# An eight-step fused block on one core: the projections of tile t+2 moved into the middle of a step, and the expansion of a gate row done in bf16 parts

### What does this kernel compute?

```python
x = x + mlstm(_gn(x), ...)
t = _to_tokens(x)
t = t + causal_attend(_ln_t(t), fc_w, fc_b, score_w)
t = t + ffn(_ln_t(t), ...)

def mlstm(x, ...):
    up = xs @ W_up.T
    x_m, z = (up[..., :INNER], up[..., INNER:])
    x_conv = conv_b + sum((xp[:, k:k + S, :] * conv_w[:, 0, k] for k in range(K)))
    x_act = jax.nn.silu(x_conv)
    q, k = blockwise(x_act, Wq), blockwise(x_act, Wk)
    v = blockwise(x_m, Wv)
    ...
    D = jnp.exp(logD - m)
    Cmat = jnp.einsum('bhid,bhjd->bhij', qh, kh) * D
    norm = jnp.maximum(jnp.abs(Cmat.sum(-1, keepdims=True)), jnp.exp(-m))
    h_cell = jnp.einsum('bhij,bhjd->bhid', Cmat / (norm + EPS), vh)
    ...
    h = (head_norm(h_cell) + skip * x_act) * jax.nn.silu(z)
    return h @ W_down.T

def causal_attend(H, ...):
    e = jnp.einsum('tne,e->tn', jnp.tanh(H @ fc_w.T + fc_b), score_w)
    ...

def ffn(x, ...):
    top_p, top_idx = jax.lax.top_k(softmax(xt @ Wr + br), 2)
    ...
```

### Which lines change?

The x_m projections of tile t+2 (`xm0`, `xm1`) move from the end of a step to the place before z and fc, in TensorE's queue, in ScalarE's and in the ring; `xm` has two buffers for that. The gate row `uq`, spread over rows and columns by products with a 0/1 matrix, is split by VectorE into three bf16 parts, stacked on 96 partitions and multiplied by a bf16 0/1 matrix of 96 rows, where it was an f32 product of 32 rows. The counts of the routing come before `y1` and `down`, and on VectorE `places` and `residual` come before the gate chain. Left out below: the declarations of the buffers and of the matrix, and indices of `xm` that follow from them.

```diff
@@ -73,18 +73,18 @@
     KV = ["k0", "v0", "k1", "v1", "k2", "v2", "k3", "v3"]
     STEP = [("logit", -3), ("hnT", -2),
-            ("st0", 0), ("st1", 0), ("z0", -1), ("z1", -1), ("fc", -2),
+            ("st0", 0), ("st1", 0), ("xm0", 2), ("xm1", 2), ("z0", -1), ("z1", -1), ("fc", -2),
             ("st2", 0), ("st3", 0), ("k0", 1), ("v0", 1), ("score", -2), ("y0", -1),
             ("k1", 1), ("v1", 1), ("k2", 1), ("v2", 1),
-            ("k3", 1), ("v3", 1), ("gateT", 1), ("q0", 1), ("q1", 1), ("y1", -1),
-            ("down0", -1), ("down1", -1), ("count", -3),
-            ("uq0", 1), ("uq1", 1), ("gtok", 1), ("xm0", 2), ("xm1", 2), ("tT", -2)]
+            ("k3", 1), ("v3", 1), ("gateT", 1), ("q0", 1), ("q1", 1), ("count", -3), ("y1", -1),
+            ("down0", -1), ("down1", -1),
+            ("uq0", 1), ("uq1", 1), ("gtok", 1), ("tT", -2)]
     def __init__(self, prologue):
         names = [(n, None) for n in prologue]
         names += [(n, 0) for n in self.FIRST + self.KV + ["gateT", "q0", "q1"]]
+        names += [(n, 1) for n in self.FIRST]
         names += [(n, 0) for n in ("uq0", "uq1", "gtok")]
-        names += [(n, 1) for n in self.FIRST]
         for t in range(T + 3):
...
@@ -195,7 +195,7 @@
         rcar = sb("rcar", [BH, 2])
         cexp2 = [sb(f"cexp{i}", [96, B, P], BF16) for i in range(2)]
-        uq = sb("uq", [BH, P])
+        uq3 = sb("uq3", [96, P])
         gm2 = sb("gm2", [BH, 2, P])
...
@@ -307,6 +307,8 @@
         ya = [buf.rearrange("p (g c) -> p g c", c=C) for buf in ya]
+        uq = uq3[0:BH]
+        uparts = uq3[:, :].bitcast(BF16).rearrange("p (i w) -> p i w", w=2)[:, :, 1]
         parts2 = [g3[:, :, :].bitcast(BF16).rearrange("p k (i w) -> p k i w", w=2)[:, :, :, 1] for g3 in g32]
...
@@ -450,13 +452,15 @@
                 taken(act, t, f"xm{f}")
-                nc.scalar.activation(cacc[:, f], xm[:, f, :, 0:P], ACT.Identity, bias=vecs[:, 0, f:f + 1],
+                act.wait_ge(sem("halo_moved"), 2 * t + f + 1)
+                nc.scalar.activation(cacc[:, f], xm2[t % 2][:, f, :, 0:P], ACT.Identity, bias=vecs[:, 0, f:f + 1],
                                      scale=convw[:, f, 0:1]).then_inc(sem("tap0_done"), 1)
             def xm_copy(t, f):
                 bank, read = arrived(act, t, f"xm{f}")
-                act.wait_ge(sem("halo_moved"), 2 * t + f + 1)
-                nc.scalar.activation(xm[:, f, :, CONV - 1:], bank[:, :].rearrange("p (b i) -> p b i", b=B),
+                if t > 1:
+                    act.wait_ge(sem("halo_moved"), 2 * (t - 1) + f + 1)
+                nc.scalar.activation(xm2[t % 2][:, f, :, CONV - 1:], bank[:, :].rearrange("p (b i) -> p b i", b=B),
                                      ACT.Copy).then_inc(read, 1)
...
@@ -604,10 +608,10 @@
             gate_inputs(0)
             q_copy(0)
+            for f in range(HALVES):
+                xm_copy(1, f)
             gate_exps(0)
             gtok_copy(0)
-            for f in range(HALVES):
-                xm_copy(1, f)
             for f in range(HALVES):
...
@@ -625,6 +629,9 @@
                 if now:
                     exps(t, 2)
+                if two:
+                    for f in range(HALVES):
+                        xm_copy(t + 2, f)
                 if nxt:
...
@@ -668,8 +675,6 @@
                     gtok_copy(t + 1)
                 if two:
-                    for f in range(HALVES):
-                        xm_copy(t + 2, f)
                     for f in range(HALVES):
...
@@ -802,9 +807,9 @@
                 for f in range(HALVES):
                     bank, written = claim(pe, t, f"uq{f}")
-                    pe.wait_ge(sem("uq_ready"), t + 1)
+                    pe.wait_ge(sem("uparts_ready"), t + 1)
                     for b in range(B):
-                        last = mm(bank[:, P * b:P * b + P], spread[:, f, b].rearrange("p h d -> p (h d)"), uq[:, :],
+                        last = mm(bank[:, P * b:P * b + P], spread[:, f, b].rearrange("p h d -> p (h d)"), uparts,
                                   start=True, stop=True)
...
@@ -938,8 +943,8 @@
             gate_rows(0)
             queries(0)
+            up(1, 0, ("xm0", "xm1"))
             gate_cols(0)
-            up(1, 0, ("xm0", "xm1"))
             head(0, 0)
...
@@ -961,6 +966,8 @@
                 if now:
                     values(t, 1)
+                if two:
+                    up(t + 2, 0, ("xm0", "xm1"))
                 if one:
...
@@ -993,6 +1000,8 @@
                 if nxt:
                     queries(t + 1)
+                if last:
+                    counts(t - 3)
                 if one:
...
@@ -1000,15 +1009,11 @@
                 if one:
                     down(t - 1)
-                if last:
-                    counts(t - 3)
                 if now:
                     head(t, 7)
                     values(t, 6)
                 if nxt:
                     gate_cols(t + 1)
-                if two:
-                    up(t + 2, 0, ("xm0", "xm1"))
                 if nxt:
...
@@ -1150,17 +1156,19 @@
                 if t == 0:
-                    v.memset(xm[:, f, :, 0:CONV - 1], 0.0).then_inc(sem("halo_moved"), 1)
+                    v.memset(xm2[0][:, f, :, 0:CONV - 1], 0.0).then_inc(sem("halo_moved"), 1)
                 else:
+                    taken(dve, t - 1, f"xm{f}")
                     dve.wait_ge(sem("conv_done"), 2 * t - 1 + f)
-                    v.tensor_copy(xm[:, f, :, 0:CONV - 1], xm[:, f, :, P:P + CONV - 1]).then_inc(sem("halo_moved"), 1)
+                    v.tensor_copy(xm2[t % 2][:, f, :, 0:CONV - 1], xm2[(t - 1) % 2][:, f, :, P:P + CONV - 1]
+                                  ).then_inc(sem("halo_moved"), 1)
             def conv(t, f):
                 dve.wait_ge(sem("tap0_done"), 2 * t + f + 1)
                 for k in range(1, CONV):
                     if k > 1:
                         dve.wait_ge(sem("tap_done"), (2 * t + f) * (CONV - 2) + k - 1)
-                    v.scalar_tensor_tensor(cacc[:, f], xm[:, f, :, k:k + P], convw[:, f, k:k + 1], cacc[:, f],
+                    v.scalar_tensor_tensor(cacc[:, f], xm2[t % 2][:, f, :, k:k + P], convw[:, f, k:k + 1], cacc[:, f],
                                            ALU.mult, ALU.add
...
@@ -1198,6 +1206,13 @@
                                 ).then_inc(sem("parts_ready"), 1)
+            def gate_cols(t):
+                dve.wait_ge(sem("uq_ready"), t + 1)
+                v.tensor_tensor(uq3[BH:2 * BH], uq3[0:BH], uparts[0:BH], ALU.subtract).then_inc(sem("uparts_half"), 1)
+                dve.wait_ge(sem("uparts_half"), t + 1)
+                v.tensor_tensor(uq3[2 * BH:3 * BH], uq3[BH:2 * BH], uparts[BH:2 * BH], ALU.subtract
+                                ).then_inc(sem("uparts_ready"), 1)
+
             def qprime(t):
...
@@ -1466,18 +1482,19 @@
                 if now:
                     weigh(t, 5)
+                if last:
+                    places(t - 3)
                 if one:
                     gated(t - 1, 1)
                 if late:
                     mix_stats(t - 2)
                 if now:
                     weigh(t, 6)
-                if nxt:
-                    gate(t + 1)
                 if one:
                     residual(t - 1)
-                if last:
-                    places(t - 3)
+                if nxt:
+                    gate(t + 1)
+                    gate_cols(t + 1)
                 if late:
```

More of the change, by code:

```diff
@@ L134, in block_kernel @@
         ofbatch = sb("ofbatch", [96, B], BF16)
-        spread = sb("spread", [BH, HALVES, B, HPH, DH])
+        spread = sb("spread", [96, HALVES, B, HPH, DH], BF16)
         lower8 = sb("lower8", [P, E, E])
@@ L177, in block_kernel @@
         gr = sb("gr", [C, B])
-        xm = sb("xm", [P, HALVES, B, CONV - 1 + P])
+        xm2 = [sb(f"xm{i}", [P, HALVES, B, CONV - 1 + P]) for i in range(2)]
         cacc = sb("cacc", [P, HALVES, B, P])
@@ L775, in qkv @@
                     taken(pe, t, "xm1")
-                xmb = [xm[:, f, b, CONV - 1:] for f in range(HALVES)]
+                xmb = [xm2[t % 2][:, f, b, CONV - 1:] for f in range(HALVES)]
                 xact = xact2[t % 2]
@@ L1090, in _ @@
             chain(v.memset(lcar[:, :], 0.0))
-            chain(v.memset(xm[:, :, :, :], 0.0))
+            for buf in xm2:
+                chain(v.memset(buf[:, :, :, :], 0.0))
             chain(v.memset(vext2[0][:, :, :, :], 1.0))
@@ L1423, in _ @@
             gate(0)
+            gate_cols(0)
             qprime(0)
@@ L1474, in step @@
                     weigh(t, 6)
+                if one:
+                    residual(t - 1)
                 if nxt:
                     gate(t + 1)
-                if one:
-                    residual(t - 1)
-                if last:
-                    places(t - 3)
+                    gate_cols(t + 1)
                 if late:
@@ L1641, in _ @@
             chain(g.memset(spread[:, :, :, :, :], 0.0))
-            for f in range(HALVES):
```

(5 more changed lines are left out.)

### Where does the old version spend its time?

How to read it: one execution, slowest core, us unless ns; L and a number is a source line. 1 busy time by engine, 2 the same in 40 slices (tenths; PEclk the granted TensorE clock), 3 DMA queues, 4 the chain that set the end, 5 groups by cost and what they waited for, 6 DMA issues and landing times.

```text
span 768.4 us, 13391 instructions
## 1 busy us (share of the span) xinstructions
PE 634.5 (83%) x3802; PEld 507.6 (66%) x3803; DVE 429.0 (56%) x1432; ACT 328.9 (43%) x860; POOL 266.8 (35%) x270
## 2 busy tenths in 40 slices
PE   6489999989899899898899989985510999999960
PEld 4357777657667587675667767673310999999960
DVE  6525452555556645746635553557455567767645
ACT  3355345354535244443433533334420555555530
POOL 7010140411411243253244036126554344554440
PEclk9589859999869558978955985656555899999995
DMA  7700000000000000000000000000002122222219
GB/s 169 216 1 1 1 1 0 2 1 1 1 0 1 1 15 15 0 15 15 1 3 15 12 0 19 12 0 29 28 29 70 46 66 64 65 63 64 64 34 325
DMA packets 34578, 28.14 MB, mean 37 GB/s; under 512 B 6824, under 2 KB 30266, under 8 KB 34529
## 3 DMA queue, kind: packets, MB, share of 16 engines
q1 hardware_dynamic: 24288, 16.45, 7.7%
q0 software_dynamic: 4352, 8.47, 3.1%
q10 hardware_dynamic: 5888, 2.62, 1.2%
HBM read 16.36 MB, written 11.67 MB: 36 GB/s over the span
## 4 chain that ended last, share of the span: by engine, by line
PE 57%; DVE 15%; issue 8%; DMA 7%; POOL 5%; ACT 2%; DVEq 2%; SPq 2%; POOLq 0%; ACTq 0%
PE pS L831 9%; PE pO L850 8%; PE pG L769 7%; PE pO L1050 4%; POOL expert_rows L1706 3%; PE pO L841 2%; PE pG L807 2%; DVE cacc L1163 2%; PE pS L1037 2%; PE pG L779 2%; PE pA L824 2%; PE pA L825 2%; PE pA L827 2%; PE pA L1037 2%; DMA expert_out<-yT,vext 2%
## 5 line engine op out<-in xcount | busy, mean ns | idle before, releaser
L831 PEld LDWEIGHTS pS<-qT,xact 32*128 32x128 f32 x512 | 74.4, 219 | 34.5 <-issue 32.4
L1215 DVE TENSOR_TENSOR PT<-pS,D 128x512 f32<-128x512 f32 x64 | 44.0, 687 | 85.8 <-ACT D L536 63.0
L831 PE MATMUL pS<-qT,xact 32*128 32x128 f32 x512 | 88.6, 321 | 0.0
L1698 POOL TENSOR_TENSOR var<-var,mhalf 128x16 f32<-128x16 f32 x16 | 49.2, 3077 | 99.2 <-DVE var L1247 99.2
L850 PEld LDWEIGHTS pO<-vext,PT 128*128 128x128 f32 x512 | 78.5, 233 | 6.2 <-issue 2.2
L850 PE MATMUL pO<-vext,PT 128*128 128x33 f32 x512 | 81.2, 310 | 1.5 <-DVE PT L1215 1.5
L1706 POOL DMA_INDIRECT expert_rows<-xrow,slot x64 | 65.0, 1016 | 24.3 <-issue 17.4
L536 ACT ACTIVATE D<-pA 128x512 f32<-128x512 f32 x64 | 38.0, 594 | 79.4 <-PE pA L827 77.8
L1692 POOL TENSOR_TENSOR KVm<-KV,headmask 128x1056 f32<-128x1056 f32 x7 | 16.9, 2417 | 142.6 <-PE pO L841 142.6
L769 PE MATMUL pG<-xT,wupT 128*128 128x512 f32 x64 | 58.0, 1061 | 7.4 <-DVE decay L1208 3.8
L692 ACT ACTIVATE sz<-pA,b1f 128x128 f32<-128x128 f32 x144 | 41.0, 368 | 31.0 <-PE pA L1037 31.0
(11 more groups left out here) (321 smaller groups left out, 1407.7 us busy)
## 6 DMA issues: line engine op xcount, KB each, us to landing
vs<-expert_rows SPq DMA_DIRECT2D x36, 65.0 KB
vext<-expert_rows SPq DMA_DIRECT2D x36, 65.0 KB
x_tok<-in_x SPq DMA_DIRECT2D x8, 256.0 KB, 5.9
w<-in_L_ffn_W SPq DMA_DIRECT2D x1, 2048.0 KB, 10.3
w<-in_L_ffn_W SPq DMA_DIRECT2D x8, 256.0 KB, 6.8
xT<-expert_out SPq DMA_DIRECT2D x4, 512.0 KB, 5.5
out<-x_tok ACTq DMA_DIRECT2D x8, 256.0 KB, 6.0
expert_rows<-xrow,slot POOLq DMA_INDIRECT x64, 2.3
```

The lines of the kernel that those rows point to most:

```text
L831: last = mm(pS[h % 2][:, P * b:P * b + P], xact2[t % 2][q:q + DH, f, b, :], qT2[t % 2][q:q + DH, f, b, :], start=True, stop=True)
L1215: v.tensor_tensor(PT[:, h % 2].rearrange("p b i -> p (b i)"), pS[h % 2][:, :], D[:, h % 2].rearrange("p b i -> p (b i)"), ALU.mult).then_i ...
L1698: g.tensor_tensor(ap, ap, mhalf[:, 0:n], ALU.pow).then_inc(sem(done), 1)
```

### What were the times without the change?

| | before |
|---|---|
| time, median of 3 runs | 772.73 us (762.5 to 781.64) |
| profiled execution, its own time | 770.23 us |
| its span | 768.4 us |
| TensorE busy | 634.5 us (83%) |
| VectorE busy | 429.0 us (56%) |
| ScalarE busy | 328.9 us (43%) |
| GpSimd busy | 266.8 us (35%) |
| granted TensorE clock, mean | 0.789 |
| TensorE's part of the chain that ended last | 57% |

### What was expected?

The prediction took TensorE's single queue as the longest part of the chain of waits in the first stage's eight steps. Savings of 15 + 19 less 12 give 22 us off 773, so 750 us, range 722 to 778.

### Faster or slower?

The kernel now needs 2.2% more time.

The changed kernel takes 786.31 us in the median of ten runs and the kernel before 774.89 us, also of ten. The comparison, which leaves out the runs more than 1.5% above the fastest of their kernel (one of the changed kernel took 936.76 us), gives a ratio of 1.022 with a 95% interval of 1.016 to 1.028: slower, but whether by more than 2% it doesn't settle. The profiled execution has a span of 786.3 us where it was 768.4.

What follows compares the result with a forecast made beforehand.

Steps and rivals of the forecast that it cites:

- The step that failed: Moving the x_m projections from tail to middle: clock effects priced at nothing, within 15 us either way.
- a new wait of TensorE in the tail: Between gate chain and uq expansion, residual and splits come first: 1.5 us in eight steps, 12 us lost.
- The old wait for the residual: Tail: TensorE's 3.1 us wait for the counts' bank goes; 12.3 us in four waits, about 15 in five.
- The expansion: Tail: uq's expansion falls from 3.78 us to at most 1.3, 2.5 us less eight times, about 19 us.
- the forecast sum of 22 us: Whole change: 15 us from the old wait plus 19 from the expansion, less 12 for the new wait.
- The rival in the prediction: Tail to next middle: 6 us lost at 0.50 in seven steps, 42 against 22, 793 us; slower had chance 0.11.
- Its trigger: Tail: the new wait, taken as 1.5 us a step, still drops the clock to 0.50.

### Why was the prediction wrong?

**The main cause.** The x_m projections, four instructions of 512 f32 columns each step, were the only f32 products of 512 columns in the tail of a step (from the `down` products on), and where they stand decides how long TensorE runs at 1.2 GHz. Moved to the middle and nothing else, they made the kernel 28 us slower (797.7 us against 769.7, ratio 1.044 with an interval of 1.026 to 1.063), although TensorE stood still for less of the time. Put back in the tail with all the rest of the change kept, they brought it to 760.0 us (ratio to the kernel before 0.994), against 786.3 with the whole change (1.022). In the changed kernel TensorE stands at a granted clock of 0.50 from the tail of every step to the five dense products in the middle of the next, about 31 us in a step of 65; with the projections in the tail it is 13.6 us in a step of 58 in four steps of seven. Not in every step: in the profiled run of the kernel before two steps of seven had 41 us at the low level with the projections in the tail, and why they raised the clock in one step and not in another no run here shows.

**The step that failed** is the one that priced the move at nothing. The prediction said that the tail may stay at 1.2 GHz for longer without the dense projections, and then took zero for it, within 15 us either way. No row stood behind the zero. Measured, it is 28 us with the move alone. Over seven steps the time at the low level went from 191.3 us to 223.4 us with the whole change, and to 226.9 us with the move alone. How the cost arises can be followed in the profiled run of the move alone. Heads' products of 512 bf16 columns start 0.41 us apart at 0.50 (219.50, 219.90 and 220.32 us) and 0.22 us apart at 1.00 (287.74 and 287.96 us, with the projections back in the tail), so some 0.46 of the time at 0.50 is lost. In seven steps there were 35.6 us more at 0.50, of which 0.46 are an estimated 16.4 us; TensorE was not busy for 2.5 us less; that leaves 13.9 us, and these steps took 14.0 us longer (410.6 against 396.6). Another 10.6 us had come before the first of them, with 22.6 us more at 0.50.

**The wait was sized too small.** The prediction took 1.5 us a step, 12 us, for a new wait of TensorE in the tail. There are two. The one for the split of uq is 2.2 us at most and 13.8 us in seven steps, about what was said. The other was not seen: the gate columns need the bank that VectorE frees with the product q', which stands in VectorE's queue behind the residual's statistics and the last weighting. In the kernel before VectorE stood ready for q' (it was idle for 3.1 us before it), and the second half of the 3.8 us expansion covered q' of the first. With an expansion of 0.62 us and the residual's statistics in front of q' the wait is 2.5 us, 13.7 us in seven steps; putting the projections back in the tail left 13.2 us of it. With q' moved ahead that wait fell to 3.5 us and the kernel took 775.1 us, still above the kernel before (ratio 1.024, 1.015 to 1.033): the wait cost about its own length at most and isn't the main cause.

**What was right.** The old wait for the residual, 12.3 us in four steps, went as forecast. The expansion went from 19.2 to 4.8 us in six steps, 14.4 us, where 2.5 us a step make 15 (in eight steps 20, where the prediction has 19). With the projections in the tail these parts together gave 9.6 us in medians (760.0 against 769.7, an interval that includes no change), where the forecast sum of 22 us, less the 15.5 us by which the waits were sized too small (27.5 against 12), leaves 6.5.

**The rival in the prediction came true** in kind, and its time, 793 us, lies near the 786.3 measured, but in part by luck. It had some 10 us of work more per step at 0.50, for 6 us in each of seven steps, 42 us in all. In the profiled run the low stretch grew by 4.6 us a step on average (32.1 us in seven), by 0.46 an estimated 2.1 us a step or 15 us; the waits, which cost 15.5 us more than priced, made up a part of the difference. Its trigger was half right: in the changed kernel the clock did fall right behind the new wait of 2.2 us, at 216.6 us in the step shown, but the wait isn't needed for it. With that wait filled by 3.16 us of products of 32 rows and 128 columns the clock fell all the same, with 30.7 us at 0.50 in each of five steps, and the kernel took 795.1 us. (1.4 us of waiting for the bank stayed behind them.) With it filled by 3.68 us of f32 products of 128 rows and 512 columns, which nobody reads, it took 764.3 us.

**How the parts add up** is left rough. In seven steps 7.9 us more of TensorE not busy, and 32.1 us more at 0.50, of which again 0.46 are lost, make 7.9 + 14.8 = 22.7 us; less 14.4 us of expansion this estimate is 8.3 us, and 10.5 us were measured there. Not tried: the move with the f32 expansion but the counts and the residual already ahead, so how much of the loss the shorter expansion hides or adds is open.

### What carries over to other kernels?

Before moving dense products together, look at what is left in the place that they leave, and in windows of the granted clock see how long TensorE goes until the next dense block: two blocks half a step apart gave 13.6 us at the low level in four steps of seven, one block of the same work gave 27 to 32 in each of the first five. Look at every step, since one can mislead: the kernel before had steps of 17 us at the low level and steps of 41. A busy share near 100% is no sign that the clock is up; read the duration of one product whose shape doesn't change (here 0.38 or 0.63 us) along the step. And when a long product is shortened, ask which bank wait it was hiding.

### What did the runs show of the hardware?

TensorE stood at 0.50 in stretches in which it was busy all the time: in the changed kernel it was busy for 8.00 of 8.00 us from 225 to 233 us and again from 233 to 241, at a granted clock of 0.50. What ran there were the heads' three bf16 products of 512 columns each, scores of 32 rows, weighted values of 33 columns, f32 products of 132 columns, transposes and logits of 8 columns. It left 0.50 at 247.2 us, 5.3 us into the f32 products of 512 columns.

The Trainium skill, on the page "TensorE: Matmul & The Clock Gate", Part 1 (The HAM clock gate), has it that "the default state is throttled, and activity releases the throttle". The traces here agree that work brings the clock back (at 247.2 us, as above), but not that being busy is enough: 16 us of it from 225 to 241 did not. And of two fillings of the same wait, 3.68 us of dense products and 3.16 us of small ones, only the dense one shortened the time at 0.50, to 127.4 us in seven steps against 216.8.

The level didn't hold for the same time either. Behind the five dense products of the changed kernel the clock stayed at 1.00 until the next tail, through four heads with the k, v and q products between them. Behind the two projections in the tail it came back at 287.5 us and fell again at 301.2 us; there TensorE had stood still for 0.80 us and was in a wait of 1.58 us for VectorE. In the changed kernel five falls (at 155.2, 216.6, 281.4, 346.3 and 411.2 us) came in or right behind a wait of about 2 us; with the wait filled by small products the fall at 223.8 us came without any gap in the 8 us before it. So a short wait is not what the falls have in common.
